# Weight work of a fused attention and feed-forward kernel moved to other steps, its subtractions on GpSimd held to set points, and the first two key-weight transfers issued by ScalarE

## The edit

The calls of the weight work take other steps. Output-factor products and merges go from steps 2 to 4 to steps 4 and 5, in other banks, so that keys of step 8 and values of step 9 wait for them. Units, sums and transposes of the feed-forward weights are spread over steps 2 to 12, head outputs come ahead of them in their step, and the split of the bias and the identities go from step 8 to 14. On GpSimd the context split and each subtraction wait for a count of finished norms. At the start the first two key-weight transfers are issued by ScalarE, VectorE's low key parts alternate with the merges, and the filler matmuls are 5 and 10 where they were 18 and 6. SyncE issues the transfers of the split bias later.

```diff
@@ -231,7 +231,7 @@
...
         wo_bank = [bank[7], bank[1]]
-        lora_bank = dict(zip(MERGES, (bank[n] for n in (0, 1, 2, 3, 4, 5, 4, 5, 6, 7, 6, 7, 7, 6, 7, 6))))
+        lora_bank = dict(zip(MERGES, (bank[n] for n in (0, 1, 2, 3, 4, 5, 4, 5, 6, 7, 6, 7, 0, 1, 6, 7))))
         ipa_bank = [bank[2], bank[7]]
@@ -309,8 +309,6 @@
...
             load_ctx(0)
-            for k in range(2):
-                sp.dma_start(a_wk[:, 0, k], d["Wk"][0][:, k]).then_inc(S[f"ld_k0{k}"], 16)
             sp.dma_start(X[:], d["x"]).then_inc(S["ld_x"], 16)
@@ -349,8 +347,6 @@
...
-            sp.wait_ge(S["fc_part"], 3)
-            sp.dma_start(fcrow_dram.rearrange("n k p -> k n p"), fc_part[:]).then_inc(S["fcrow_stored"], 16)
             image_values(3)
@@ -358,14 +354,17 @@
...
                     sp.dma_start(b_nd[q][row:row + NB, h, :], d["b_nd"]).then_inc(S["ld_nd"], 16)
+            sp.wait_ge(S["v_full"], STEPS)
+            sp.dma_start(b_wp[:], d["b_Wproj"]).then_inc(S["ld_wp"], 16)
+            sp.wait_ge(S["fc_part"], 3)
+            sp.dma_start(fcrow_dram.rearrange("n k p -> k n p"), fc_part[:]).then_inc(S["fcrow_stored"], 16)
+            sp.wait_ge(S["wt_done"], 4)
+            skew(0)
             sp.wait_ge(S["fcrow_stored"], 16)
...
-            sp.wait_ge(S["v_full"], STEPS)
-            sp.dma_start(b_wp[:], d["b_Wproj"]).then_inc(S["ld_wp"], 16)
-            skew(0)
             skew(1)
@@ -386,6 +385,8 @@
...
+                wait(pool, S["p_norm"], 2 * t)
                 pool.tensor_tensor(ctx_lo[t][:], ctx_raw[:, 0, :], ctx_hi[t][:].bitcast(F32), ALU.subtract).then_inc(S["ctx_lo_ready"], 1)
@@ -413,6 +414,8 @@
...
+                pool.wait_ge(S["p_norm"], (4, 6, 10, 12)[f])
                 pool.tensor_tensor(w_q[:, a, cols].rearrange("p (n k) -> p n k", k=BLK), w_raw[:, a, cols].rearrange("p (n k) -> p n k", k=BLK),
@@ -445,10 +448,8 @@
...
                     split_ctx(1)
-                if i in (7, 8):
-                    finish_weights(i - 7)
-                if i in (10, 11):
-                    finish_weights(i - 8)
+                if i in (7, 9, 13, 15):
+                    finish_weights((7, 9, 13, 15).index(i))
@@ -581,6 +582,8 @@
...
+            for k in range(2):
+                act.dma_start(a_wk[:, 0, k], d["Wk"][0][:, k]).then_inc(S[f"ld_k0{k}"], 16)
             weight_high("k", 0, wk_hi, a_wk, "wk_hi_ready")
@@ -745,10 +748,10 @@
...
-            def keys_low(h):
+            def keys_low(h, parts=range(2)):
                 cols = slice(h * HALF, (h + 1) * HALF)
-                for k in range(2):
+                for k in parts:
                     dve.wait_ge(S["wk_hi_ready"], 2 * h + k + 1)
@@ -955,8 +958,9 @@
...
             merge("k", 0)
+            keys_low(0, [0])
             merge("k", 1)
-            keys_low(0)
+            keys_low(0, [1])
             first_norm()
@@ -966,9 +970,9 @@
...
             merge("v", 3)
-            maxima(0)
             merge("k", 2)
             merge("k", 3)
+            maxima(0)
             maxima(1)
@@ -976,9 +980,6 @@
...
                     norm(i)
-                if i == 8:
-                    hidden_bias()
-                    lifting_identities()
                 if i == 9:
@@ -986,51 +987,51 @@
...
                 if i == 13:
+                    r_copy(0)
                     bq_copy(0, 0)
...
                     maxima(i + 2)
+                if i % 2 == 0 and i:
+                    head_outputs(i // 2 - 1)
                 if i == 0:
...
                     weight_units(0)
+                    weight_sums(0)
+                    weight_units(1)
                 if i == 3:
-                    weight_sums(0)
+                    weight_sums(1)
                 if i == 4:
-                    weight_units(1)
-                if i == 5:
-                    weight_sums(1)
-                    weight_units(2)
-                if i == 6:
-                    weight_sums(2)
-                    weight_units(3)
-                if i == 7:
-                    weight_sums(3)
-                if i == 12:
-                    add_bias("b", 0)
-                if i % 2 == 0 and i:
-                    head_outputs(i // 2 - 1)
-                if i == 3:
                     merge("o", 0)
                     merge("o", 1)
-                if i == 4:
+                if i == 5:
                     merge("o", 2)
                     merge("o", 3)
+                if i == 6:
+                    weight_units(2)
+                    weight_transposes(0)
+                if i == 7:
+                    weight_sums(2)
                 if i == 8:
-                    weight_transposes(0)
+                    weight_units(3)
                     weight_transposes(1)
+                if i == 9:
+                    weight_sums(3)
                 if i == 10:
...
                     weight_transposes(3)
-                if i == 13:
-                    r_copy(0)
+                    add_bias("b", 0)
+                if i == 14:
+                    hidden_bias()
+                    lifting_identities()
@@ -1066,8 +1067,8 @@
...
                               ("k", 2): ("q_done", 1),
-                              ("q", 2): ("lora_merged", nth("k", 2)), ("q", 3): ("lora_merged", nth("k", 3)), ("o", 0): ("ipa_done", 4), ("o", 1): ("q_done", 2),
-                              ("o", 2): ("lora_merged", nth("o", 0)), ("o", 3): ("lora_merged", nth("o", 1))}
+                              ("q", 2): ("lora_merged", nth("k", 2)), ("q", 3): ("lora_merged", nth("k", 3)), ("o", 0): ("k_done", 8), ("o", 1): ("v_done", 9),
+                              ("o", 2): ("q_done", 2), ("o", 3): ("ipa_done", 4)}
@@ -1140,6 +1141,9 @@
...
                 wait(pe, S["k_done"], i - 1 if i < G else i)
+                if i == 8:
+                    pe.wait_ge(S["lora_merged"], nth("o", 0))
                 cols = slice(h * P, (h + 1) * P)
@@ -1163,6 +1167,9 @@
...
                     pe.wait_ge(S["v_done"], j - 1 if j <= G + 1 else j)
+                if j == 9:
+                    pe.wait_ge(S["lora_merged"], nth("o", 1))
                 at, cols = slice(tile * P, (tile + 1) * P), half_of(n)
@@ -1439,10 +1446,10 @@
...
             pe.wait_ge(S["fcrow_zero"], 1)
-            keep_busy(18, pv_bank)
+            keep_busy(5, pv_bank)
             lora_product("k", 0)
             lora_product("k", 1)
-            keep_busy(6, pv_bank)
+            keep_busy(10, pv_bank)
             keys(0)
@@ -1481,21 +1488,18 @@
...
                     values(i + G)
-                if i == 4:
-                    lora_product("o", 2)
-                    lora_product("o", 3)
                 if i % 2 == 0 and i:
...
                     pv(i - 1)
+                if i == 4:
+                    for j in range(4):
+                        lora_product("o", j)
                 if i % 2 == 0 and i + 2 < STEPS:
...
                     image_products(1)
-                if i == 2:
-                    lora_product("o", 0)
-                    lora_product("o", 1)
                 if i == 5:
```

## What the kernel has to compute

```python
# cross-attention: x (32, 64, 256), context (32, 256, 192), 16 heads of 64, rank 32
q_in = x @ Wq + _lora(x, q_down, q_up, q_alpha)         # _lora: t @ down @ up * alpha / 32
k_in = org_ctx @ Wk + _lora(org_ctx, k_down, k_up, k_alpha)   # org_ctx: 252 tokens
v_in = org_ctx @ Wv + _lora(org_ctx, v_down, v_up, v_alpha)
out = _attention(q_in, k_in, v_in) + _attention(q_in, ipa_ctx @ Wk_ipa, ipa_ctx @ Wv_ipa)
out = out @ Wo + bo + _lora(out, o_down, o_up, o_alpha)
...
# self-attention: 64 tokens, 16 heads of 64, 10 relative terms
logits = Q @ K.T / 8 + causal_bias + einsum('bhtn,ntp->bhtp', R, D_ntT)
out = (softmax(logits) @ V) @ Wproj + bproj
...
# feed-forward: 256 -> 1024 -> 256
def block_quant(v, m_bits, bk):                          # m_bits 3, bk 32
    amax = jnp.max(jnp.abs(vb), axis=-1, keepdims=True)
    e = jnp.floor(jnp.log2(jnp.maximum(amax, tiny)))
    scale = jnp.exp2(e - m_bits)
    q = jnp.round(vb / scale) * scale
lowprec_linear: einsum('bsk,nk->bsn', block_quant(x), block_quant(w)) + b
```

## Where the time went without the edit

| | before |
|---|---|
| device time, median of 3 runs | 162.09 us (161.56 to 162.64) |
| the profiled execution | 162.13 us |
| its span on the slowest core | 159.8 us |
| TensorE busy | 149.6 us (94%) |
| VectorE busy | 105.5 us (66%) |
| ScalarE busy | 73.6 us (46%) |
| GpSimd busy | 26.5 us (17%) |
| the chain that ended last, by engine | PE 43%, DVE 19%, DMA 14%, issue 11%, SPq 7%, ACT 3% |

### Profiler output for the unedited kernel

One profiled execution on the slowest core, in us unless ns is written; L12 is line 12 of the kernel. 1 busy time (PEld: TensorE's weight loads), 2 busy tenths in 40 slices (PEclk: granted clock), 3 DMA queues, 4 the chain that ended last, 5 costly groups with the idle time before them and its releaser, 6 DMA issues.

```text
span 159.8 us, 3578 instructions; the slowest of 8 cores (157.9 to 159.8 us)
## 1 busy us (share of the span) xinstructions
PE 149.6 (94%) x1386; PEld 107.6 (67%) x1386; DVE 105.5 (66%) x285; ACT 73.6 (46%) x185; POOL 26.5 (17%) x42
## 2 busy tenths in 40 slices
PE   4999999995999999995999989999999999999993
PEld 1334855463576779764789767979937986588492
DVE  0247733889709959999998586562425795981882
ACT  3021554750944726619328375165022354536561
POOL 3141000606010401445200000000070004010100
PEclk9999999999999999999999999999999999999999
DMA  3999999999600007994000025003220350000001
GB/s 86 205 262 277 181 260 260 212 340 287 274 10 0 0 8 172 267 314 205 5 8 6 0 33 234 0 0 133 63 71 4 131 131 4 4 2 2 4 0 66
DMA packets 5318, 18.06 MB, mean 113 GB/s; under 512 B 1227, under 2 KB 1619, under 8 KB 4214
## 3 DMA queue, kind: packets, MB, share of 16 engines
q1 hardware_dynamic: 5302, 17.83, 40.0%
HBM read 16.45 MB, written 1.32 MB: 111 GB/s over the span
## 4 chain that ended last, share of the span: by engine, by line
PE 43%; DVE 19%; DMA 14%; issue 11%; SPq 7%; ACT 3%; POOL 0%; POOLq 0%; DVEq 0%; ACTq 0%
DMA ctx_raw<-in_ctxT 14%; PE bank L1151 6%; PE bank L1222 5%; PE bank L1230 4%; PE bank L1174 4%; PE bank L1290 3%; DVE pr L781 3%; PE bank L1203 3%; PE bank L1317 2%; PE bank L1130 2%; SPq L275 2%; SPq L278 2%; PE bank L1190 2%; DVE negmax L766 2%; DVE w_amax L806 1%
## 5 line engine op out<-in xcount | busy, mean ns | idle before, releaser
L513 ACT ACTIVATE pT<-bank 128x512 f32<-128x512 f32 x16 | 9.6, 601 | 12.9 <-PE bank L1203 12.9
L507 ACT ACTIVATE pr<-bank,negmax 128x252 f32<-128x252 f32 x32 | 14.7, 472 | 0.0
L781 DVE TENSOR_SCALAR pr<-pr,rinv 128x252 f32<-128x252 f32 x32 | 13.4, 460 | 0.6
L491 ACT ACTIVATE v<-bank 128x512 f32<-128x512 f32 (+1 forms) x16 | 9.6, 598 | 8.1 <-PE bank L1174 4.2
L482 ACT ACTIVATE kT<-bank 128x504 f32<-128x504 f32 x16 | 9.6, 598 | 6.6 <-PE bank L1151 6.6
L788 DVE COPY oT<-bank 128x256 f32<-128x256 f32 x8 | 3.4, 423 | 13.3 <-PE bank L1222 13.3
L1203 PE MATMUL bank<-ident,pr 128*128 128x128 f32 x64 | 10.2, 281 | 2.0 <-DVE pr L782 1.9
L432 POOL TENSOR_TENSOR rstd<-var,minus_half 128x1 f32<-128x1 f32 (+1 forms) x4 | 2.5, 618 | 55.2 <-DVE var L676 41.9
L1203 PEld LDWEIGHTS bank<-ident,pr 128*128 128x128 f32 x64 | 7.1, 140 | 6.2 <-DVE pr L782 2.8
L505 ACT ACTIVATE pr<-shift 128x8 f32<-128x8 f32 x16 | 3.4, 215 | 17.0 <-DVE shift L768 17.0
L416 POOL TENSOR_TENSOR w_q<-w_raw,w_unit 128x1024 bf16<-128x1024 f32 x4 | 7.7, 1920 | 21.2 <-DVE w_raw L834 21.2
(11 more groups left out here) (163 smaller groups left out, 350.5 us busy)
## 6 DMA issues: line engine op xcount, KB each, us to landing
w_ipa<-in_W_ipa SPq DMA_DIRECT2D x2, 768.0 KB, 19.1
ctx_raw<-in_ctxT SPq DMA_DIRECT2D x2, 514.0 KB, 14.1
a_wq<-in_Wq SPq DMA_DIRECT2D x2, 512.0 KB, 15.1
a_wv<-in_Wv SPq DMA_DIRECT2D x2, 512.0 KB, 14.6
a_wo<-in_Wo SPq DMA_DIRECT2D x1, 1024.0 KB, 12.0
w_raw<-in_w_fc SPq DMA_DIRECT2D x1, 1024.0 KB, 8.6
w_raw<-in_w_proj SPq DMA_DIRECT2D x1, 1024.0 KB, 10.7
b_wq<-in_b_Wq SPq DMA_DIRECT2D x1, 1024.0 KB, 8.1
```

Source lines behind the costliest of these rows:

```text
L491: act.activation(v[j // G % 2][0:m, j % G, :], value_bank(j)[0:m, :], ACT.Copy).then_inc(S["v_done"], 1)
L507: m = act.activation(pr[q][:, b, 0:ORG], s_view[q][:, b, 0:ORG], ACT.Exp, bias=negmax[q][:, 0, b:b + 1], accum_out=sums[q][:, 0, b:b + 1])
L781: dve.tensor_scalar(pr[q][:, b, 0:ORG], pr[q][:, b, 0:ORG], rinv[q][:, 0, b:b + 1], None, ALU.mult)
```

## Measured

The edit cost 6.4% of the run time.

The changed kernel takes 172.51 us (median of 4 runs, 171.4 to 172.85) against 161.82 us for the kernel before on the same chip. The ratio is 1.064, with a 95% interval of 1.0575 to 1.0706: 10.7 us slower, where 160.0 us was forecast. The profiled execution took 171.4 us, with a span of 169.2 us on its slowest core. In a few executions the four cores of one die show a lower clock and take longer (one of 178.47 us of the last experiment); the ratios leave these out.

The account below looks back on a forecast made before the run. TensorE, busy 149.6 of 159.8 us, bounds the kernel in steps 1 to 15; only its gaps can be won. Gains of 1.9 + 0.2 + 0.4, less 0.4 for swallowed shifts, make 2.1 us: 160.0 us, range 158.0 to 162.3.

Parts of the forecast that it names:

- The price of step 2: Step 2: weight work behind the head outputs ends the third norm near 53.3 us, giving back some 1.5 us.
- The clock was forecast for the start only: At the start: with 5 fillers instead of 18, TensorE idles until the factors land and its first products stay slow.
- spreading removes TensorE's wait of 1.70 us: Weight work, VectorE's list from 62 to 73 us: spreading it removes TensorE's wait of 1.70 us for a key copy.
- The start was taken as zero: At the start: key transfers leave perhaps 1 us earlier, alternation costs 1.2 us more on VectorE; taken as zero.
- a risk that the forecast named: At the start: the key transfers hold the context back, part of the slower case's 3.5 us loss.
- the 1.2 us of the alternation: At the start: low parts alternating with merges wait for ScalarE's copies of 0.65 us, 1.2 us more on VectorE.
- an earlier arrival: At the start: the two key transfers, for which merges wait 2.71 us, leave ScalarE's queue perhaps 1 us earlier.
- Its own way to a slower kernel: At the start: fewer fillers and a delayed context lose 3.5 us, giving 163.5 us; slower by over 1%: 0.10.
- The gain of 1.9 us in step 1: Step 1: the wait puts GpSimd's second context split behind VectorE's norm, gaining about 1.9 us of TensorE's 1.95 us wait.

Follow-up runs that it names:

- the last experiment: Kernel with the three head outputs moved and the old start, GpSimd's second context split no longer waiting for norms: 159.04, 159.27 and 160.13 us, ratio 0.9816.

## Review

### Why the prediction was wrong

The forecast was 160.0 us, 2.1 us less than before; the kernel took 172.51 us, 10.7 us more.

**The main cause is the order of calls on VectorE in steps 2, 6 and 8.** The change has VectorE make the head outputs (a copy of 0.42 us each) ahead of the weight work. They wait for TensorE's products of probabilities and values, 4.0 to 6.3 us of idle VectorE ahead of the copies of steps 2, 4, 6 and 8, and the weight work that could have filled this time in steps 2, 6 and 8 runs behind them, ahead of the next norm, for which TensorE waits. With these three copies alone put behind the weight work the kernel took 162.18 us, ratio 0.9995 in place of 1.064: 10.4 us. With only those of steps 6 and 8 put back it took 168.41 us, so step 2 costs 6.5 us and the two others 4.0. The forecast had put 1.5 us on step 2 and nothing on the others.

**The price of step 2 was mis-sized.** The forecast saw this order in step 2 and set 1.5 us on it. The normalisation (norm) of step 3, which TensorE's transposes need, ended at 53.12 us where 53.3 had been forecast, and TensorE's wait for it was 1.99 us. What failed is the step that took the delay as over with this wait: TensorE's next keys waited 1.27 us more for a copy of ScalarE, which stands behind exponentials, behind maxima, behind the same late norm. The late norm runs on through three engines. With TensorE's gaps filled by matmuls that add no result, the distance from the first to the second head output was 11.90 us against 7.76 us with the right order, so waiting alone is 4.1 us there.

**The clock was forecast for the start only.** Behind the gaps matmuls start 0.43 us apart in place of 0.23, and the granted clock falls to 0.83 and 0.75 in the stretches of 8 us from 48 to 64, a mix of the levels of 1.2 and 2.4 GHz. Filling three gaps with 20 matmuls that add no result, the order untouched, gave 169.79 us: 2.5 us are the clock's own, and what is left between that kernel and the one with the right order, about 8 us, is waiting. The Trainium skill, "TensorE: Matmul & The Clock Gate", section "HAM oscillation — how this bites in real kernels", tells of matmuls that start slow again after a wait for a transfer. By that rule a late result is paid twice, and the traces agree, here with waits of 1.99 and 1.27 us for other engines.

**The forecast that spreading removes TensorE's wait of 1.70 us failed.** In the kernel before, TensorE waits so long for a key copy at 73.56 us. In the changed kernel the same wait for a key copy stands at 79.97 us with 1.71 us: step 6 had been given units and a transpose (2.7 us) behind the head outputs, as step 2 had. The forecast applied the argument to step 2 and not to steps 6 and 8. With the three copies moved TensorE is busy from 64 to 80 us without a gap, so this wait is gone; spread work does pay, but only ahead of what VectorE waits for.

**The start was taken as zero and costs 3.6 us.** The change let ScalarE issue two key transfers, put VectorE's low key parts in turn with the merges of the low-rank products, and ran 5 and 10 filler matmuls (they add no result) in place of 18 and 6. On top of the right order, the old start gave 158.57 us and the new one 162.18. The parts, undone one after the other, by the ratios to the kernel before (0.9995 at first): the key transfers on SyncE's queue behind the context, 0.994; the fillers back to 18 and 6, 0.9899; the low parts behind both merges, 0.9782. That is 0.9, 0.7 and 1.9 us, with intervals that overlap from step to step. The queue did delay the context (first use at 8.49 us against 6.49), a risk that the forecast named, for some 0.9 us. The forecast weighed the 1.2 us of the alternation against an earlier arrival that never counted, because the keys need the context too. Its own way to a slower kernel had 3.5 us lost at the start, by fewer fillers and the delayed context; the size fits, but by luck, as these two gave 1.6 us and the alternation, which it didn't name there, 1.9. Most of the 3.6 us is a clock that falls on some cores. With the old start all 40 core executions kept 1.000 and ended at 155.9 us in the median. With the new one 52 of 80 kept 0.998 or more and ended at 156.9 us, 1.0 us later; the other 28 ended at 159.2 us, and in nine of ten executions the slowest core was one of these.

**The gain of 1.9 us in step 1 came, but less than half of it by the mechanism named.** The forecast laid it all to GpSimd's split of the context, which ran beside the norm and made 0.61 us of VectorE's work into 2.54 us; GpSimd now waits until the norm is done. From the transposes of step 0 to those of step 1 the kernel before takes 4.37 us on most cores and 4.90 on its slowest, the changed kernel 2.80: 1.6 and 2.1 us gained. But with the right order and the old start, taking GpSimd's wait out again gave 3.64 us on every core, with TensorE waiting 0.68 us, so that wait is worth 0.84 us. The rest comes with other changes ahead of step 1 that no run undid one by one. In the time of the slowest core even the 0.84 us lies within the scatter (ratios 0.9816 and 0.9782, with overlapping intervals). The wait of 1.95 us was read on one core; on the seven others it was 1.43 us. The Trainium skill, "GPSIMD Engine Reference", section "1. Specifications", says that GpSimd shares its SBUF interfaces with VectorE and contends with it in a two-port mode or with two SBUF inputs. The trace agrees that the two contend: 2.54 and 2.56 us beside it, 0.61 us alone. Which of the two conditions holds here no run shows.

### What to carry to other kernels

In an in-order engine, work that is free to move belongs ahead of the call that waits for another engine, never between that call and the next result that the bounding engine needs: here the place of three copies of 0.42 us was worth 10.4 us. When a delay is priced, follow the late result through every engine's list until the bounding engine has its next two inputs, and check each step that has the same pattern, not just the first. Then add what the clock takes behind the gap.

### What the runs showed of the hardware that was not expected

- Filler matmuls in a gap bring back part of a loss without removing any wait: 1.5% here, from 20 of them, with the real ones behind them starting 0.23 to 0.24 us apart and not 0.43.
- A gap of 1.95 us in step 1, or of 1.70 us in step 8, left the clock of the kernel before at full. In the changed kernel a gap of 1.99 us and, four transposes later, one of 1.27 to 1.71 us did not. On its slowest core the clock had fallen by the end of the first gap (the four transposes took 1.09 us), on the other seven only after it (0.66 us). Why 1.95 us alone leaves the clock and 1.99 us doesn't always was not tried.
- The cores of one execution differ in the clock they keep, and the slowest sets the time. With the transfers put back alone, one core ended at 155.8 us with a clock of 0.999 and another at 159.5 us with 0.977; with the whole start put back all eight kept 1.000 and ended between 155.3 and 157.6 us. A start that loses the clock on about a third of the cores (28 of 80) sets the time nearly always (nine of ten), with eight cores to try it. The granted clock on record can miss a fall: in the kernel with the gaps filled one core starts its first keys 0.43 us apart under a recorded 1.00.
